# Rounded products in a recurrent cell, earlier ranks in a router, and a combination fed gather by gather

### Which function is being tuned?

```python
def _L0_ffn_ref(x, ...):                      # N = 1250, E = 64 experts, K = 6
    router_logits = x @ router_w.T + bias
    shared_out = sum(silu(x @ g.T) * (x @ u.T) @ d.T for the 2 shared experts) / 2
    topk_p, topk_i = top_k(softmax(router_logits), K)
    topk_p = topk_p / (sum(topk_p) + 1e-09)
    # slot of a row within its expert: its rank among the rows that chose it
    expert_in[expert, slot] = x[row]          # slots over C = 234 are dropped
    expert_out = (silu(expert_in @ w_gate.T) * (expert_in @ w_up.T)) @ w_down.T
    return shared_out + segment_sum(gate * expert_out, row)

def _L1_gnn_ref(h, ...):
    m = relu(concat(h[src], edge_attr) @ W1.T + b1) @ W2.T + b2
    agg = segment_sum(m, dst)
    gi, gh = agg @ W_ih.T + b_ih, h @ W_hh.T + b_hh          # 1250 x 1536 each
    r, z = sigmoid(i_r + h_r), sigmoid(i_z + h_z)
    n = tanh(i_n + r * h_n)
    h_new = (1.0 - z) * n + z * h
    return h + gamma * (h_new - run_mean) * rsqrt(run_var + BN_EPS) + beta
```

### Which lines change?

Four edits, the first of two parts.

1. Routing. The scores are made turned round: 64 experts by 1250 columns, in three pieces, into banks 0 to 2 (12 products instead of 40); ACT copies each piece to `lt`, and PE turns its ten tiles back into the place where the scores stood. The turned tiles of `nT` use banks 4 and 5 instead of 0 and 1. PE computes the ranks behind the sixth turned tile (`EARLY`), ahead of the shared experts, whose first gate product no longer waits until ACT has copied all tiles (the up product does). On DVE the first `hidden` stands behind the entries of the seventh tile.
2. Experts. ACT's wait for the indices at the start is gone.
3. Combination. Each gather has a semaphore of its own, and PE adds gather by gather (8 records for each) instead of block by block.
4. Cell. `cell_inputs` is a block that keeps the product with `w2` and the bias; `cell` is a new one. The weights stand in DRAM gate by gate and come gate by gate into two buffers (`wraw`, 256 or 512 KB a gate, the first two during `cell_inputs`). ACT and DVE cut each gate's weights, `nT` and the sum `agg` (the former `aT`) into a rounded part and a rest, and PE runs three products for each one of before: 96 x 3 x 3 pieces.

```diff
@@ routing, PE
-                for b in range(NB):
-                    for k in range(KD):
-                        mm = pe.matmul(lg[:, b * NE:b * NE + NE], c.nT[:, k, b * B:b * B + B], wr[:, k, :],
+                for a, w in SPANS:
+                    for k in range(KD):
+                        mm = pe.matmul(c.psf[0:NE, a:a + w], wr[:, k, :], c.nT[:, k, a:a + w],
+                                       start=(k == 0), stop=(k == KD - 1))
+                    mm.then_inc(s_lt, 1)
+                for b in range(NB):
+                    pe.wait_ge(s_lte, (b * B + B + 511) // 512)
+                    mm = pe.transpose(lg[:, b * NE:b * NE + NE], lt[:, b * B:b * B + B], c.ident[0:NE, 0:NE])
                 mm.then_inc(s_lg, 1)
...
-                pe.wait_ge(s_te, NB)
+                for b in range(EARLY):
+                    turn(b)
+                ranks()
+                for b in range(EARLY, NB):
+                    turn(b)
                 pe.wait_ge(s_wgu, 16)
...
                     if m >= 1:
                         pe.wait_ge(s_h, m)
+                    else:
+                        pe.wait_ge(s_te, NB)
...
-                    if m == 0:
-                        ranks()
@@ routing, ACT
+                for i, (a, w) in enumerate(SPANS):
+                    act.wait_ge(s_lt, i + 1)
+                    act.activation(lt[:, a:a + w], c.psf[0:NE, a:a + w], ACT.Copy).then_inc(s_lte, 1)
@@ routing, DVE
-                hidden(0)
-
                 dve.wait_ge(s_rank, 1)
...
                     ins.then_inc(s_entry, 1)
+                    if b == EARLY:
+                        hidden(0)
@@ experts, ACT
-                act.wait_ge(s_idx, 2)
@@ combination, PE
-                    pe.wait_ge(s_p[b % PS], 16 * TOPK * (b // PS + 1))
...
-                    for m in range(KD):
-                        for k in range(TOPK):
+                    for k in range(TOPK):
+                        pe.wait_ge(s_p[b % PS][k], 16 * (b // PS + 1))
+                        for m in range(KD):
@@ cell, PE (new)
+                for n, (m, g, of) in enumerate(GATES):
+                    j = n % 4
+                    if j == 0 and m >= 1:
+                        pe.wait_ge(s_n, m)
+                    elif n >= 2:
+                        pe.wait_ge(s_free, 3 * m + j - 1)
+                    pe.wait_ge(s_wl, n + 1)
...
+                            for p, (w, x) in enumerate(((wh, high), (wh, low), (wl, high))):
+                                for a, size in SPANS:
+                                    mm = pe.matmul(c.psf[:, at + a:at + a + size], w[:, n % 2, t, :],
@@ cell, ACT (new): the rounded part of gate n's weights
+                    act.wait_ge(c.s_raw[n % RAW], loaded(n))
+                    if n >= 2:
+                        act.wait_ge(s_mm, n - 1)
+                    act.activation(wh[:, n % 2, 0:size, :], c.raw[:, n % RAW, 0:size, :], ACT.Copy).then_inc(s_wh, 1)
@@ cell, DVE (new): their rest
+                    dve.wait_ge(s_wh, n + 1)
+                    dve.tensor_tensor(wl[:, n % 2, 0:size, :], c.raw[:, n % RAW, 0:size, :],
+                                      wh[:, n % 2, 0:size, :].bitcast(F32), ALU.subtract).then_inc(s_wl, 1)
```

More of the change, by code:

```diff
@@ L925, in _ @@
                         act.wait_ge(s_rs[b % RS], 16 * (b // RS))
-                    act.activation(rows[:, b % RS, :], c.ps[0:B, b % 2, :], ACT.Copy).then_inc(s_te, 1)
+                    act.activation(rows[:, b % RS, :], c.ps[0:B, 4 + b % 2, :], ACT.Copy).then_inc(s_te, 1)
                 for m in range(FS // P):
@@ L1322, in experts @@
         part = ctx.enter_context(nc.sbuf_tensor("part", [B, PS, TOPK, D], F32))
-        s_p = [c.sem(f"co_p{i}") for i in range(PS)]
+        s_p = [[c.sem(f"co_p{i}_{k}") for k in range(TOPK)] for i in range(PS)]
         s_sum, s_x = c.sem("co_sum"), c.sem("co_x")
@@ L1573, in _, with cell_inputs @@
                                        bias=c.one[0:B, 0:1]).then_inc(s_hot, 1)
-def cell(c, d, w2, s_w2):
+def cell_inputs(c, d, w2, s_w2):
     nc = c.nc
+    c.s_raw = [c.sem(f"ce_raw{i}") for i in range(RAW)]
     with ExitStack() as ctx:
         sb = lambda name, shape, dt: ctx.enter_context(nc.sbuf_tensor(name, shape, dt))
-        wih = sb("wih", [P, KD, G3], F32)
-        whh = sb("whh", [P, KD, G3], F32)
         diag = sb("diag", [B, 2, B], F32)
@@ L1585, in cell @@
         degb = sb("degb", [P, N], F32)
[L1586 to L1596, removed]
+        s_ones, s_diag, s_db, s_dbe, s_mm, s_a, s_step, s_std = (c.sem("ci_" + n) for n in (
+            "ones", "diag", "db", "dbe", "mm", "a", "step", "std"))
         with nc.Block() as block:
@@ L1599, in _ @@
             def _(sp):
-                sp.dma_start(whh[:, :, :], d["whh"]).then_inc(s_whh, 16)
-                sp.dma_start(wih[:, :, :], d["wih"]).then_inc(s_wih, 16)
+                for n in range(RAW):
+                    gate_load(c, sp, d, n)
             @block.gpsimd
@@ L1622, in _ @@
                                 .then_inc(s_db, 1)
[L1623 to L1643, removed]
@@ L1669, in _ @@
+                act.activation(c.sc[:, :], c.p("var"), ACT.Sqrt, bias=c.eps[:, 0:1]).then_inc(s_std, 1)
             @block.vector
@@ L1689, in _ @@
                 dve.wait_ge(s_std, 1)
[L1690 to L1694 removed]
+                then(dve.reciprocal(c.sc[:, :], c.sc[:, :]))
+                then(dve.tensor_tensor(c.sc[:, :], c.sc[:, :], c.p("gamma"), ALU.mult))
+                then(dve.tensor_tensor(c.sh[:, :], c.sc[:, :], c.p("mean"), ALU.mult))
+                then(dve.tensor_tensor(c.sh[:, :], c.p("beta"), c.sh[:, :], ALU.subtract))
+                then(dve.tensor_tensor(c.bs[:, :], c.p("bih")[:, 0:8], c.p("bhh")[:, 0:8], ALU.add))
                 dve.wait_ge(s_dbe, NB)
@@ L1697, in _ @@
                     dve.wait_ge(s_mm, m + 1)
-                    dve.scalar_tensor_tensor(aT[:, m, :], degb[:, :], c.p("b2", m), tile_sum(c, m % 2 * 3),
+                    dve.scalar_tensor_tensor(c.agg[:, m, :], degb[:, :], c.p("b2", m), tile_sum(c, m % 2 * 3),
                                              ALU.mult, ALU.add).then_inc(s_a, 1)
-                for m in range(KD):
-                    n = KD + 4 * m
+RAW = 2
+GATES = [(m, g, of) for m in range(KD) for g, of in ((2, "h"), (0, "hi"), (2, "i"), (1, "hi"))]
@@ L2013, in _inputs @@
     a["w2"] = tile(v["L1_gnn_W2"].T)
-    a["wih"] = tile(v["L1_gnn_W_ih"].T)
-    a["whh"] = tile(v["L1_gnn_W_hh"].T)
+    gates = lambda w: np.ascontiguousarray(tile(w.T).reshape(P, KD, G3 // P, P).transpose(0, 2, 1, 3))
+    a["wih"], a["whh"] = gates(v["L1_gnn_W_ih"]), gates(v["L1_gnn_W_hh"])
     for name, base, spline in (("kw1", "L1_ffn_w1_base", "L1_ffn_w1_spline"),
```

167 lines of the change are left out of this document (126 added, 41 removed).

### What does the profiler show before the change?

One profiled execution on the slowest core, in us unless ns is written; L12 is line 12 of the kernel. 1 busy time (PEld: TensorE's weight loads), 2 busy tenths in 40 slices (PEclk: granted clock), 3 DMA queues, 4 the chain that ended last, 5 costly groups with the idle time before them and its releaser, 6 DMA issues. The chain is left out here.

```text
span 2350.4 us, 36485 instructions
## 1 busy us (share of the span) xinstructions
PE 2012.6 (86%) x10667; PEld 1497.2 (64%) x10667; DVE 1330.9 (57%) x1905; ACT 1088.9 (46%) x1732; POOL 645.7 (27%) x470
## 2 busy tenths in 40 slices
PE   5877798878949999999957869999999984899998
PEld 2556343355537777777756358888655544898997
DVE  6574576444137667676600534555312129999996
ACT  2553565221037667676600136666201125766674
POOL 3000200001755434354266066777100004000000
PEclk8998899878979999999988889999999998999999
DMA  2200861013038778887545157777400021000001
GB/s 90 79 1 1 275 208 27 23 60 123 2 115 293 280 252 287 313 296 278 189 137 142 69 152 183 191 192 192 148 0 0 0 108 54 1 1 1 0 0 44
DMA packets 118430, 282.55 MB, mean 120 GB/s; under 512 B 51264, under 2 KB 58426, under 8 KB 108542
## 3 DMA queue, kind: packets, MB, share of 16 engines
q1 hardware_dynamic: 50478, 189.25, 23.3%
q0 software_dynamic: 67792, 91.34, 13.8%
HBM read 242.05 MB, written 53.89 MB: 126 GB/s over the span
## 5 line engine op out<-in xcount | busy, mean ns | idle before, releaser
L1955 PE MATMUL ps<-ft,kw 128*128 128x125 f32 x2880 | 343.7, 280 | 35.8 <-DVE ft L1880 22.8
L1955 PEld LDWEIGHTS ps<-ft,kw 128*128 128x128 f32 x2880 | 332.2, 194 | 49.5 <-DVE ft L1880 29.0
L1130 POOL DMA_INDIRECT xg<-nrows,idx x128 | 214.2, 1674 | 266.1 <-PE ps L1156 237.4
L1449 POOL DMA_INDIRECT pg<-prows,srcI x170 | 209.3, 1231 | 80.1 <-issue 46.2
L1480 PE MATMUL ps<-ehot,msg 125*128 125x125 f32 x1360 | 164.5, 280 | 18.4 <-ACT ehot L1572 12.2
L1480 PEld LDWEIGHTS ps<-ehot,msg 125*128 125x128 f32 x1360 | 159.1, 195 | 31.3 <-issue 20.5
L1904 ACT ACTIVATE ksq<-ksrc,kn 128x750 f32<-128x750 f32 (+2 forms) x144 | 116.5, 813 | 97.4 <-DVE cube L1863 97.4
L1169 PE MATMUL ps<-wh,xh 128*128 128x512 f32 x364 | 151.4, 416 | 6.9 <-DVE xl L1289 4.9
L1824 POOL COPY ksrc<-nT 128x500 f32<-128x500 f32 (+1 forms) x10 | 10.8, 1075 | 519.0 <-SPq L1815 279.6
L1216 ACT ACTIVATE wh<-wexp 128x2048 fp32r<-128x2048 f32 x64 | 122.6, 1918 | 62.1 <-DVE gates L1270 62.1
L1276 DVE TENSOR_TENSOR wgl<-wexp,wh 128x2048 fp32r<-128x2048 f32 x64 | 146.6, 2291 | 2.3 <-ACT wh L1216 2.0
(11 more groups left out here) (276 smaller groups left out, 4114.3 us busy)
## 6 DMA issues: line engine op xcount, KB each, us to landing
wexp<-wexp_d SPq DMA_DIRECT2D x64, 1024.0 KB
wexp<-wexp_d SPq DMA_DIRECT2D x64, 512.0 KB
yrows<-y SPq DMA_DIRECT2D x91, 256.0 KB
yrows<-nought POOLq DMA_DIRECT2D x1, 16384.0 KB, 55.7
attr<-attr_d SPq DMA_DIRECT2D x42, 250.0 KB
kw<-kw_d SPq DMA_DIRECT2D x2, 4608.0 KB, 19.1
qs<-qk SPq DMA_DIRECT2D x32, 156.2 KB, 6.7
ks<-qk SPq DMA_DIRECT2D x32, 156.2 KB, 6.9
```

The costliest lines, as they stand in the source:

```text
L1130: pool.indirect_dma_start(xg[:, e % 2, h, :], None, d["nrows"], bass.IndirectOffsetOnAxis(ap=idx[:, 2 * e + h:2 * e + h + 1], axis=0), bou ...
L1449: pool.indirect_dma_start(pg[:, p % 4, t % 2, :], None, d["prows"], bass.IndirectOffsetOnAxis(ap=c.srcI[:, t:t + 1], axis=0)).then_inc(s_g ...
L1955: mm = pe.matmul(out[:, m * B:m * B + B], w[:, k, f, m * P:m * P + P], ft[:, f % RF, a:a + B], start=False, stop=False, skip_group_check=True)
```

### How long did it take before?

| what | us |
|---|---|
| median of three runs | 2359.25 (2355.25 to 2361.3) |
| the profiled execution, its own time | 2353.27 |
| its span, first to last instruction | 2350.4 |
| PE busy / DVE / ACT / POOL | 2012.6 / 1330.9 / 1088.9 / 645.7 |
| mean granted clock of PE | 0.943 |

### Faster or slower?

Change in run time: -2.6%.

The changed kernel takes 2296.95 us (median of four runs, 2292.54 to 2298.39) against 2360.28 for the kernel before (four runs, 2355.25 to 2361.31): a ratio of 0.9736 with a 95% interval of 0.9721 to 0.9751. The forecast was 2300 in 2282 to 2319. The profiled execution takes 2292.54 us, its span 2290.8; against the profiled one of before that is 60.7 us less, where the sum had 59.7.

A forecast was written before the change was run, and what follows sets the result against it. POOL's late scatters were taken to end routing, PE alone to bound the cell, a whole tile to follow the combination's last gather. Gains 34.4 + 21.0 + 4.3 = 59.7 us off 2353.27 gave 2293.6, forecast 2300 us, range 2282 to 2319.

The forecast's parts named there:

- Cell: Cell: three rounded products replace each float32 one; 34.4 us less, bounds 27 to 36.
- the record: Cell: a rounded record at 0.229 us for 512 columns, 0.105 for 226, making 162.1 us of products.
- The clock: Cell's start: PE idle about 5.5 us, then half clock for the first 3.1 us, costing 1.6 us.
- the later gates' conversions: Cell: rounding of later gates put at nothing, hidden beside PE's running gate; tightest chain 5.5 us against 6.75.
- Routing: Routing: earlier scores and ranks free POOL at 638.5, DVE's shared experts end the block; 21.0 us less.
- The bound of 28 us: Routing: upper bound of the gain, with ranks and the shared experts' first step at full clock.
- Combination: Combination's end: only 8 of 48 records left behind the last gather; 4.3 us less (3.7 to 4.7).
- Experts: Experts: ACT starts some 2 us earlier but PE waits for gathered rows; gain 0 (0 to 1 us).
- The scatters: Routing rival, chance 0.12: scatters slowed by 0.45 us each stay the block's end; gain 3.6 us, total 2317.
- Three quarters: Cell rival, chance 0.07: a rounded product takes a quarter of a float32 one; products 151 us, total 2289.
- PE's wait between gates: Cell rival, chance 0.07: a 5.5 us conversion chain ahead of each of 15 gates adds 83 us; total 2383.
- The offset to the median: Whole kernel: the runs' median lies 6.0 us above the profiled execution, added to 2293.6 for the forecast.

The follow-up runs named there:

- c_fill: The changed kernel with four useless float32 products on PE at the start of the cell's block, during the wait for the roundings: 2294.33 us.
- c_two: The changed kernel without the cell's product of the sources' rest by the rounded weights, two products instead of three: 2249.21 us.
- r_ranks: The changed kernel with the scores made as before, the ranks still ahead of the shared experts: 2303.52 us.
- r_scores: The changed kernel with the ranks back behind the shared experts' first step and DVE's first hidden ahead of them; turned scores stay: 2315.68 us.
- only_comb: The kernel before with the combination's edit alone: 2354.93 us, 0.9979 of before.
- c_warm: The changed kernel with the roundings of the first gate's weights and nT moved one block earlier, into cell_inputs: 2296.54 us.
- c_f32: The changed kernel with float32 products in the cell, weights coming gate by gate, no roundings: 2327.03 us.

### Why was the prediction right, point by point?

**What bounds.** The reading held for all three places: scatters at the end of routing, PE alone in the cell, a whole tile behind the last gather. The experiments with one edit each show gains of 28.7, 28.0 and 4.2 us where the sum had 34.4, 21.0 and 4.3. The total was closer than its terms by luck: the cell's 5.3 us too much and routing's 6.0 too little cancelled, and so did most of what the untouched stretches did in the profile (-2.0, -3.1, +5.8, +0.6), all put at nothing.

**Cell: 5.3 us too much.** The mis-sized term is the record. The prediction took 0.229 us for 512 columns from an expert's products; here the median is 0.236, with 0.105 for 226 columns, so 166.2 us at full clock instead of 162.1. The nearer rows were the attention's scores, which mix 512 and 226 columns too: there a 512-column record next to a 226-column one takes 0.234 to 0.236 us in the median. The prediction had 0.238 in its bounds only, and its lower bound for the cell, 27, held the 29.1. The start was 3.55 us later, as summed (3.6). The clock cost 2.5 (c_fill) instead of 1.6, since 5.7 us and not 3.1 stood at 0.50. The record's 4.1 and the clock's 0.9 make up 5.0 of the 5.3. Of the later gates' conversions nothing was on the path, as said; c_two shows how little slack that had.

**Routing: 6.0 us too little.** The chain was the right one and DVE ended it. Up to the end of the ranks the steps hold: scores at DVE 12.0 us into the block (forecast 11.4), ranks done at 28.7 (28.7), where a mask 0.6 us later and ranks 0.7 us shorter than taken cancelled. Behind them the last four tiles took 3.33 us and not 4.9; the first step ran at full clock where the one of before lost 3.0 us to the lower one (19.87 us for two products, 16.8 now); and PE no longer waits 0.82 us for DVE's second `hidden`, 1.1 us with what followed from it. Of before:

```profile
591.34 25.45 PE L320 MATMUL ps<-nT,wgu 128*128 128x512 f32 x72 [0.82 <-DVE hs L972]
```

These are three separate omissions. Only that of the first step is the clock's: it came to 1.00 with the ranks ahead of the step, also in r_ranks, and not in r_scores, and the sum carried the lower clock of before along. (The bound of 28 us had the full clock there, the sum had not.) The tiles' clock did not rise, 0.57 in their stretch; they ran one behind the other, where the sum took the price of a tile between two waits, 1.21 us, and not that of four in a row, 3.97 us. The wait hung on the place of the ranks: with them behind the first step DVE comes to this `hidden` only after all entries, and r_scores still shows 0.83 us of it, r_ranks none. One sum of the forecast is off by 0.15 us: 505.65, 10.1 and 1.2 make 516.95 and not 517.1. The later terms move with it by as much.

**Combination.** 4.8 in the profile, just above the bound of 4.7, and 4.2 in the runs of only_comb, whose interval reaches from 1.2 to 8.5 us; forecast 4.3. All fourteen traces agree: from the last gather to the end of DVE's last sum it is 11.7 to 13.4 us in the four without the edit, 7.1 to 9.6 in the ten with it.

**Experts.** Alone the edit is worth nothing that can be told, as said. Yet the experts' block takes 513.6 to 517.8 us in the nine traces that have all the routing of the change or half of it together with this edit, and 517.7 to 520.1 in the five that lack one or both: some 3 us between the means, outside the forecast's 0 to 1. Neither edit alone shows it (520.1 and 519.2). The nine have the other two edits as well, so no run gives it to this pair, and its cause stays open.

**Rivals.** The scatters were not slowed (91.7 us for all, as before) and POOL had 7 us to spare, so they did not stay the end; in r_scores, where they start late, they do. Three quarters fell: 166.2 of 201.7 is 0.82. A rounded record of 512 columns takes 0.236 us against 0.858 for the two of a float32 product, 0.275 and not a quarter. The Trainium skill (FP8 and Floating Point Precision, TensorE Precision Notes) counts four passes for a true float32 product; by that count, an estimate of 151 us for the cell, its products would have been 15 us shorter than the 166.2 that this trace's records give at full clock. PE's wait between gates is zero here and 1.1 us at most with the shorter gates of c_two.

**The offset to the median.** It was taken over as 6.0 us from before; in after it is 4.4. The trace of before has the shortest edge network of the fourteen, which would account for it, but the executions that were not profiled show no stretches, so this is not shown.

### What carries over to other kernels?

When an edit moves work ahead of an engine's long run, ask again at which clock that run will start, and which waits of the old trace stay; the old trace's lower clock and its waits need not come along. Take a record's price from a place that mixes the same sizes in the same order, not from the purest row. And before the whole is compared, compare the stretches that the change does not touch: one of them can move by more than a single edit is worth.

### Not expected of the hardware

- The edge network's stretch, with the same code, varied by 13.5 us over fourteen traces; half of that is more than the combination's edit is worth.
- Idle time of PE of 5.26 us ahead of the cell put the granted clock to 0.50 for the first 5.7 us of its products; in c_warm 2.05 us, with 0.49 some 17 us before, to 0.50 for 3.4 us that began 0.75 us after the start; 1.71 us in the trace of before and 1.88 in c_f32 left it at 1.00.
- Rounded records of 226 columns start the next after 0.105 us, those of 512 after 0.237 us where other weights begin, 0.233 where the weights stay. Each of the cell's 864 records has a weight load of its own in the trace, also where the weights stay, so these rows do not tell what a change of weights costs.
